# Layer 0 of a spectral network: the 64-channel spectra made from the 3 input channels inside the mode products

### What is the reference?

```python
def _spectral_conv(h, w1, w2):
    xf = jnp.fft.rfft2(h)
    top = jnp.einsum('bixy,ioxy->boxy', xf[:, :, :M1, :M2], w1)
    bot = jnp.einsum('bixy,ioxy->boxy', xf[:, :, -M1:, :M2], w2)
    of = jnp.zeros(xf.shape, dtype=xf.dtype)
    of = of.at[:, :, :M1, :M2].set(top)
    of = of.at[:, :, -M1:, :M2].set(bot)
    return jnp.fft.irfft2(of, s=(h.shape[-2], h.shape[-1]))
h = jnp.einsum('bhwi,ic->bhwc', x, fc0_w) + fc0_b
h = h.transpose(0, 3, 1, 2)
for l in range(LAYERS):
    sc = _spectral_conv(h, w1r[l] + 1j * w1i[l], w2r[l] + 1j * w2i[l])
    pw = jnp.einsum('bihw,oi->bohw', h, pw_w[l]) + pw_b[l][None, :, None, None]
    y = sc + pw
    ...
    h = jax.nn.gelu(y, approximate=False)
```

### What does the change do?

The separate stage goes, with its load, its store to `spectra` and the memset before it. The b phase of layer 0 now makes its own stationary operands. `x_spectra` is loaded into four groups of 8 rows on partitions 0, 32, 64 and 96, held in the idle tile `tok`. In each of the 32 steps TensorE does, after the 16 products of a row x, one round of four matmuls (each 32 x 128 stationary, 512 columns moving, one bank each) for a coming row; VectorE evicts two of these banks in one copy and ScalarE the other two, straight into `b_d`. That eviction puts the images innermost, so the stationary operand of a product is contiguous (`p (y x b)`) where it had a stride of 64 elements (`p (b y x)`). In layer 0 the products use banks 0 to 3 alone, where they alternated between 0 to 3 and 4 to 7, and banks 4 to 7 serve the rounds. The 4 MB loads of spectra go from layer 0. Layers 1 to 3 are as before.

```diff
-        x_done = sem("x_done", 1)
-        z_x = dma_sem("z_x", 1, 0)
-        z_mm = sem("z_mm", 8, 16, "tensor")
-        z_ev = sem("z_ev", 8, 8, "scalar")
-        z_st = dma_sem("z_st", 1, 16)
+        z_x = dma_sem("z_x", 4, 0)
+        z_mm = [sem(f"z_mm{g}", 4) for g in range(4)]
+        z_ev = sem("z_ev", 4)
+        z_ea = sem("z_ea", 4)
...
-        XN = NX // 4 * 2
+        x_part = tok.rearrange("p b t -> p (b t)")
...
-            loads += [(fc0x[4 * b:4 * b + 3, 64 * b:64 * b + 64], ins["fc0_w"]) for b in range(2)]
-            loads += [(fc0x[4 * b + 3:4 * b + 4, 64 * b:64 * b + 64], ins["fc0_b"].rearrange("(a c) -> a c", a=1)) for b in range(2)]
+            loads += [(fc0x[32 * g + 4 * r:32 * g + 4 * r + 3, 64 * r:64 * r + 64], ins["fc0_w"]) for g in range(4) for r in range(2)]
+            loads += [(fc0x[32 * g + 4 * r + 3:32 * g + 4 * r + 4, 64 * r:64 * r + 64], ins["fc0_b"].rearrange("(a c) -> a c", a=1)) for g in range(4) for r in range(2)]
...
-            sp.wait_ge(*x_done.at(0))
 
             x_pairs = ins["x"].rearrange("(q b) c n -> q (b c) n", b=2)
-            x_halves = x_spectra.rearrange("k r i (q b) m -> k q (r i) (b m)", q=2)
-            spectra_halves = spectra.rearrange("k p (q b) m -> k q p (b m)", q=2)
-
-            def start_load(it, buf, src):
-                sp.wait_ge(*z_mm.at(it - 2))
-                sp.sem_inc(sp_turns, 1)
-                sp.dma_start(arena[0:8, buf * HW:buf * HW + HW], src).then_inc(z_x.sems[buf], 16)
-
-            def start_store(it, buf, dst):
-                sp.wait_ge(*z_ev.at(it))
-                sp.sem_inc(sp_turns, 1)
-                o = 2 * HW + buf * HW
-                sp.dma_start(dst, arena[:, o:o + HW]).then_inc(z_st.sems[buf], 16)
-
-            for q in range(2):
-                start_load(q, q, x_halves[0, q])
-            with sp.Fori(0, NX // 4 - 1) as k:
-                for q in range(2):
-                    start_store(2 * k + q, q, spectra_halves[k, q])
-                    start_load(2 * k + (q + 2), q, x_halves[k + 1, q])
-            for q in range(2):
-                start_store(XN - 2 + q, q, spectra_halves[NX // 4 - 1, q])
-            for buf in range(2):
-                sp.wait_ge(*z_st.of(XN - 2 + buf, buf))
-                sp.sem_inc(sp_turns, 1)
+            x_quarters = x_spectra.rearrange("k r i (g b) m -> k g (r i) (b m)", g=4)
+
+            def load_x(k, buf):
+                for g in range(4):
+                    sp.dma_start(x_part[32 * g:32 * g + 8, 2048 * buf:2048 * buf + 2048], x_quarters[k, g]).then_inc(z_x.sems[buf], 16)
...
-                load_d(0, 0)
+                    load_d(0, 0)
+                else:
+                    load_x(0, 0)
                 load_w(1, 1)
-                load_d(1, 1)
+                if func is ACT.Gelu:
+                    load_d(1, 1)
+                else:
+                    load_x(1, 1)
                 with sp.Fori(0, NX // 8 - 1) as j:
                     for v in range(8):
                         store(8 * j + v, v % 2)
                         if v % 2 == 1:
                             load_w(4 * j + v // 2 + 2, v // 2 % 2)
-                        if v % 4 == 3:
+                        if v % 4 == 3 and func is ACT.Gelu:
                             load_d(2 * j + v // 4 + 2, v // 4)
+                        elif v % 4 == 3:
+                            for g in range(4):
+                                sp.wait_ge(*z_mm[g].at(2 * j + v // 4))
+                                sp.sem_inc(sp_turns, 1)
+                            load_x(2 * j + v // 4 + 2, v // 4)
...
-            pool.wait_ge(*a_f2e.at(XT - 1))
-            pool.memset(arena[:, 0:2 * HW], 0.0).then_inc(x_done.sem, 1)
+            pool.memset(x_part, 0.0).then_inc(s_zero.sem, 1)
...
-            pe.wait_ge(*x_done.at(0))
             pe.wait_ge(s_inputs.sem, INPUTS)
-            with pe.Fori(0, XN // 2) as j:
-                for u in range(2):
-                    it = 2 * j + u
-                    pe.wait_ge(*z_x.of(it, u))
-                    for n in range(8):
-                        pe.wait_ge(*z_ev.at(it - 1, n + 1))
-                        xt = arena[:, u * HW + n * BANK:u * HW + (n + 1) * BANK]
-                        pe.matmul(ps[:, n, :], fc0x[:, :], xt, start=True, stop=True).then_inc(z_mm.sem, 1)
+
+            def x_round(k, buf, r):
+                if r == 0:
+                    pe.wait_ge(*z_x.of(k, buf))
+                pe.wait_ge(*z_ev.at(k, r))
+                pe.wait_ge(*z_ea.at(k, r))
+                pe.sem_inc(pe_waits, 1)
+                for g in range(4):
+                    o = 2048 * buf + BANK * r
+                    pe.matmul(ps[:, 4 + g, :], fc0x[32 * g:32 * g + 32, :], x_part[32 * g:32 * g + 32, o:o + BANK],
+                              start=True, stop=True).then_inc(z_mm[g].sem, 1)
+
+            def b_first():
+                for r in range(4):
+                    x_round(0, 0, r)
+
+                def step_x(j, v, more):
+                    x = 8 * j + v
+                    if v % 4 == 0:
+                        pe.wait_ge(*z_ev.at(2 * j + v // 4))
+                        pe.wait_ge(*z_ea.at(2 * j + v // 4))
+                    pe.wait_ge(*b_wn.at(x))
+                    dv = b_d[v // 4].rearrange("p (y x b) -> p x y b", b=B, y=M2)
+                    wv = b_w[v // 2 % 2].rearrange("p (x r y o) -> p x y r o", x=2, r=2, o=C)[:, v % 2]
+                    for n in range(4):
+                        pe.wait_ge(*(b_ev if n % 2 == 0 else b_ea).at(x - 1, n // 2 + 1))
+                        for i in range(4):
+                            y = 4 * n + i
+                            mm = pe.matmul(ps[0:B, n, i * 128:i * 128 + 128], dv[:, v % 4, y], wv[:, y], start=True, stop=True)
+                        mm.then_inc(b_mm.sem, 1)
+                    if more:
+                        x_round(2 * j + v // 4 + 1, 1 - v // 4, v % 4)
+                with pe.Fori(0, NX // 8 - 1) as j:
+                    for v in range(8):
+                        step_x(j, v, True)
+                for v in range(8):
+                    step_x(NX // 8 - 1, v, v < 4)
...
                     a_phase(a_base(layer), NP, int(EXCHANGED[layer - 1]))
-                b_phase(layer)
+                    b_phase(layer)
+                else:
+                    b_first()
...
-            with act.Fori(0, XN // 2) as j:
-                for u in range(2):
-                    it = 2 * j + u
-                    act.wait_ge(*z_st.of(it - 2, u))
-                    for n in range(8):
-                        act.wait_ge(*z_mm.at(it, n + 1))
-                        o = 2 * HW + u * HW + n * BANK
-                        act.activation(arena[:, o:o + BANK], ps[:, n, :], ACT.Copy).then_inc(z_ev.sem, 1)
+            def x_evac(k, buf, r):
+                for g in (2, 3):
+                    act.wait_ge(*z_mm[g].at(k, r + 1))
+                act.activation(b_d[buf].rearrange("p (m g q b) -> p g q m b", g=4, q=4, b=8)[:, 2:4, r],
+                               ps[:, 6:8, :].rearrange("p g (b m) -> p g m b", b=8), ACT.Copy).then_inc(z_ea.sem, 1)
...
+                if func is ACT.Gelu:
+                    with act.Fori(0, NX // 2) as j:
+                        for u in range(2):
+                            b_evac(xbase + 2 * j + u, u, 4 * u)
+                else:
+                    for r in range(4):
+                        x_evac(0, 0, r)
+                    with act.Fori(0, NX // 8 - 1) as j:
+                        for v in range(8):
+                            b_evac(8 * j + v, v % 2, 0)
+                            x_evac(2 * j + v // 4 + 1, 1 - v // 4, v % 4)
+                    for v in range(8):
+                        b_evac(NX - 8 + v, v % 2, 0)
+                        if v < 4:
+                            x_evac(NX // 4 - 1, 1, v)
...
+            def x_evac(k, buf, r):
+                for g in (0, 1):
+                    dve.wait_ge(*z_mm[g].at(k, r + 1))
+                dve.tensor_copy(b_d[buf].rearrange("p (m g q b) -> p g q m b", g=4, q=4, b=8)[:, 0:2, r],
+                                ps[:, 4:6, :].rearrange("p g (b m) -> p g m b", b=8)).then_inc(z_ev.sem, 1)
...
```

More of the change, by code:

```diff
@@ L428, in _ @@
             sp.dma_start(a_y[0][0:B], x_src[2]).then_inc(a_ld.sems[0], 16)
-            sp.wait_ge(s_zero.sem, 9)
+            sp.wait_ge(s_zero.sem, 10)
             loads = [(pwb[64 * b:64 * b + 64, 0:LAYERS], ins["pw_b"]) for b in range(2)]
@@ L734, in b_phase @@
                         if v % 4 == 0:
-                            pe.wait_ge(*b_ld.of(layer * (NX // 4) + 2 * j + v // 4, v // 4))
+                            pe.wait_ge(*b_ld.of((layer - 1) * (NX // 4) + 2 * j + v // 4, v // 4))
                         pe.wait_ge(*b_wn.at(xbase + x))
@@ L1278, in _, with b_evac @@
             a_phase(0, XT, ACT.Identity)
-            with act.Fori(0, XN // 2) as j:
-                for u in range(2):
-                    it = 2 * j + u
```

(38 more changed lines are left out.)

### What did one profiled run look like?

How to read it: one execution, slowest core, us unless ns; L and a number is a source line. 1 busy time by engine, 2 the same in 40 slices (tenths; PEclk the granted TensorE clock), 3 DMA queues, 4 the chain that set the end, 5 groups by cost and what they waited for, 6 DMA issues and landing times.

```text
span 7988.5 us, 327405 instructions
## 1 busy us (share of the span) xinstructions
PE 6577.1 (82%) x142381; PEld 4228.3 (53%) x142381; DVE 4832.7 (60%) x6940; ACT 4343.7 (54%) x4449; POOL 492.7 (6%) x271
## 2 busy tenths in 40 slices
PE   6789978878888868888888788789887999977666
PEld 2777763348566633476666434676664333324444
DVE  1137779971677789914777799428776222235555
ACT  4136655531677755514777555227776888863333
POOL 0320000014000000041000000220000000000000
PEclk8899999999999989989999899989998999988888
DMA  5967769989899979898999899889997333330000
GB/s 201 317 236 273 275 255 308 313 283 323 339 385 375 382 274 313 294 315 315 382 380 384 298 314 313 293 289 391 381 384 306 138 145 140 143 89 4 4 4 4
DMA packets 476222, 2109.16 MB, mean 264 GB/s; under 512 B 63776, under 2 KB 261280, under 8 KB 379040
## 3 DMA queue, kind: packets, MB, share of 16 engines
q1 hardware_dynamic: 476064, 2106.71, 72.5%
HBM read 1295.00 MB, written 809.50 MB: 263 GB/s over the span
## 4 chain that ended last, share of the span: by engine, by line
issue 65%; PE 19%; POOL 5%; DMA 5%; ACT 4%; DVE 2%; ACTq 0%; SPq 0%; POOLq 0%; DVEq 0%
PE ps L843 5%; DMA arena<-field 4%; POOL arena L664 3%; POOL arena L663 2%; PE ps L767 2%; PE ps L852 2%; ACT arena L1256 2%; PE ps L774 1%; ACT arena L1339 1%; DVE arena L1694 1%; PE ps L859 1%; PE ps L791 1%; ACT arena L1318 0%; PE ps L743 0%; PE ps L880 0%
## 5 line engine op out<-in xcount | busy, mean ns | idle before, releaser
L1256 ACT ACTIVATE arena<-arena,norm 128x1024 f32<-128x1024 f32 x1024 | 1227.7, 1237 | 462.6 <-DMA arena<-field 461.9
L1318 ACT ACTIVATE arena<-ps,small 128x1024 f32<-128x1024 f32 x1024 | 1082.9, 1108 | 573.3 <-PE ps L774 519.1
L1634 DVE BATCH_NORM_STATS2 stats_ax<-arena 128x512 f32 (+1 forms) x2048 | 1263.5, 682 | 198.8 <-ACT arena L1318 198.7
L1263 ACT ACTIVATE arena<-arena,norm 128x1024 f32<-128x1024 f32 x784 | 910.9, 1234 | 712.0 <-DMA arena<-field 696.0
L743 PE MATMUL ps<-arena 128*128 128x128 f32 x4096 | 904.2, 389 | 180.7 <-DMA arena<-spectra 92.0
L774 PEld LDWEIGHTS ps<-cst,arena 32*64 32x64 f32 x65536 | 798.7, 133 | 442.6 <-issue 384.0
L767 PE MATMUL ps<-arena,pw 64*64 64x512 f32 x6144 | 817.0, 637 | 256.1 <-ACT arena L1318 246.3
L743 PEld LDWEIGHTS ps<-arena 128*128 128x128 f32 x4096 | 897.6, 312 | 190.2 <-issue 190.0
L1587 DVE STREAM_TRANSPOSE arena<-arena 128x1024 f32<-128x1024 f32 x784 | 907.0, 1228 | 26.2 <-ACT arena L1263 26.2
L774 PE MATMUL ps<-cst,arena 32*64 32x64 f32 x65536 | 847.3, 235 | 36.2 <-issue 36.2
L687 PE MATMUL ps<-arena,cst 64*32 64x512 f32 x6272 | 603.6, 601 | 312.2 <-DVE arena L1601 312.2
(11 more groups left out here) (321 smaller groups left out, 6125.3 us busy)
## 6 DMA issues: line engine op xcount, KB each, us to landing
arena<-field SPq DMA_DIRECT2D x448, 2048.0 KB, 9.2
field<-arena SPq DMA_DIRECT2D x256, 2048.0 KB, 12.4
arena<-spectra SPq DMA_DIRECT2D x32, 4096.0 KB, 16.7
products<-arena SPq DMA_DIRECT2D x128, 1024.0 KB, 6.3
arena<-products SPq DMA_DIRECT2D x256, 512.0 KB, 12.6
spectra<-arena SPq DMA_DIRECT2D x192, 512.0 KB, 3.9
spectra<-arena SPq DMA_DIRECT2D x16, 2048.0 KB, 7.1
arena<-in_wr SPq DMA_DIRECT2D x64, 512.0 KB, 7.4
```

What stands on the lines that cost most here:

```text
L1256: act.activation(v, v, func, bias=norm[:, 1:2], scale=norm[:, 0:1]).then_inc(s_h.sem, 1)
L1263: act.activation(a_x[buf][:, cols], a_y[buf][:, cols], func, bias=norm[:, 1:2], scale=norm[:, 0:1]).then_inc(a_h.sem, 1)
L1318: act.activation(c_o[1 - buf][:, o:o + 2 * BANK], ps[:, bank:bank + 2, :].rearrange("p a b -> p (a b)"), ACT.Identity, bias=layer_bias).th ...
L1634: dve.bn_stats(stats[:, (p - 1) * 8 + n, :], c_o[1 - buf][:, n * BANK:(n + 1) * BANK]).then_inc(c_bn.sem, 1)
```

### What were the times without the change?

| | us |
|---|---|
| median time of three runs | 7994.64 |
| time of the profiled execution | 7990.47 |
| its span in the trace | 7988.5 |
| TensorE busy | 6577.1 (82%) |
| weight loads of TensorE (overlap it) | 4228.3 (53%) |
| VectorE busy | 4832.7 (60%) |
| ScalarE busy | 4343.7 (54%) |
| GpSimd busy | 492.7 (6%) |

### What did the forecast say?

The prediction took the weights' loads to bound layer 0 at 6.6 us a row: 32 rows from 80 us end at 293 instead of 498, about 205 us saved, so 7790 us, range 7742 to 7840.

### Did it help?

The edit saved 2.5% of the run time.

The changed kernel took 7800.73 us (median of 4 runs, 7786.86 to 7806.27), the kernel before 7998.57 us in the same comparison. The ratio is 0.9752, with a 95% interval of 0.9734 to 0.977: about 198 us less.

What follows compares the result with a forecast made beforehand.

Steps and rivals of the forecast that it cites:

- The stage goes off the path: the first product at 80 us, 170 us gone.: Layer 0: without the separate stage and its 64 MB of traffic, the first product starts at 80 us instead of 250.
- With a contiguous stationary operand 16 products cost 3.9 us instead of 7.3, the round 1.2.: Layer 0, TensorE: with images innermost, products take 3.9 us and the round about 1.2, together 5.1 us a row.
- Evictions with a stride could make it slower.: Layer 0 rounds: strided 1024-element evictions of some 5 us each would give about 8010 us; chance of slower 0.03.
- The load of the weights lands sooner once the 4 MB loads are gone: 6.6 us a row.: Layer 0 weights: landing shortens from 8.5 to some 6 or 7 us, so a row costs 6.6 us, not 7.6.
- The sum of this step: Layer 0 weights: landing 8.5 us, GpSimd 3.8, evictions and issue about 3; 15 us for two rows, 7.6 a row.
- The sum: Layer 0: 32 rows from 80 us end at 293 instead of 498, about 205 us saved, giving 7790 us.
- its time at 5.1 us a row: Layer 0: the kernel's time if rows ran at TensorE's pace of 5.1 us, put at 7745 us.

### Why was the prediction right, and where it was right by luck?

**Main cause.** The 198 us come from the separate stage of layer 0 and its hand-over leaving the path. The kernel before with that stage left out, and its mode products untouched, took 7812.21 us against 8001.23: 189 us less. Its first product started at 82.9 us instead of 250.0, and its products took 248.2 us as before (248.0), so 167 of the 189 us are the earlier start. The whole change took 7800.73 (7998.57 before in its comparison); the 11 us between the two kernels are not clear of noise. What is left, the new layout, 32 MB fewer loads and the folded matmuls, ends the products only 3 us earlier (328.3 against 331.1 us).

**"The stage goes off the path: the first product at 80 us, 170 us gone."** Right in kind, 13 us off: the first product came at 93.4 us, 156.6 earlier. I gave the four first rounds of 32-row matmuls hardly any time, but they took 14.8 us (78.67 to 93.43). Each waits for the eviction of the one before, and runs at the lower clock level (granted clock 0.51) after TensorE was idle for 17.75 us: 2.09 us of matmuls instead of 1.14, and 1.22 us of eviction, with the hand-overs 3.6 to 4.0 us a round.

**"With a contiguous stationary operand 16 products cost 3.9 us instead of 7.3, the round 1.2."** Right: 3.84 and 1.14 us at the full clock. With the stride put back the products of a row took 7.26 us again. The median record of a weight load was 192 ns contiguous and 312 ns with the stride of 256 bytes. This fits what the Trainium skill says on the page "SBUF — State Buffer", section "Door 1: The DMA port swizzle": the memory is read in lines of 16 bytes, and each access that moves to another line pays; for float32 a stride is free up to four elements. Of strides only this one, of 64 elements, was run.

**"Evictions with a stride could make it slower."** They did not: the strided copy of 1024 elements took 1.22 us on VectorE and 1.02 on ScalarE, and just as long with the images outermost, where it is read and written in long runs.

**"The load of the weights lands sooner once the 4 MB loads are gone: 6.6 us a row."** This step failed. A row took 7.34 us (234.9 us for 32). From issue to GpSimd's start the load took 8.5 us, as before. The medians from issue to landing, in the kernel before (260 to 460 us, where the DMA engines were busy 96%) and in the changed one (85 to 300 us, 65%):

```profile
arena<-in_wi SPq DMA_DIRECT2D x13, 512.0 KB, 9.3
```
```profile
arena<-in_wi SPq DMA_DIRECT2D x13, 512.0 KB, 9.0
```

With 4 MB less to move every four rows the landing came 0.3 us sooner, where the forecast had 1.5 to 2.5. The page "DMA: Bandwidth & Descriptors" of the Trainium skill, section "Latency and other measured facts", says that a lighter load on the memory makes a transfer's fixed cost smaller. These landing times can't show it, since they hold the queueing too: with the weights issued ahead of the 1 MB store instead of behind it the median was 7.0 us (120 to 280 us). So part of what a load waits for is the store before it; the rest was not taken apart.

The sum of this step was also set up wrongly. It took the chain (wait, load, GpSimd's two steps) as 15 us for two rows. The weights have two buffers, so a buffer comes round once in four rows: the chain, plus the two rows that use it. With the chain at 15 us and rows of 4.84 us that is an estimate of 24.7 us for four rows, 6.2 a row, without any faster landing. With the input spectra loaded earlier, where only the chain of the weights is left, it was 16.6 + 10.8 = 27.4 us for four rows, and 6.5 us a row over the stage (208.7 us for 32). That the forecast of 6.6 fits this kernel is luck: the landing was put too short and the two rows were left out.

**What the prediction did not see.** It has no term for the loads of the input spectra. They are issued behind the store and the weights of the last row of a group, one row ahead of their use. From the end of that row to the round that needs them 15.4 us pass, and only one row lies between. Together with the weights' chain (15.0 us) this makes four rows 31.6 us long in the mean, against 19.4 us of TensorE's work. Issued three rows earlier, the products took 208.7 us instead of 234.9, so these 26 us are about what separates the measured 7.34 us a row from the forecast 6.6. With the weights also issued ahead of the store it was 198.2 us, and the kernel 7755.59 us.

**What the layout was worth.** With the stride put back into the changed kernel it took 7868.86 us, 68 more, so the faster products paid for the folded work: without them a row would have taken 9.65 us instead of 7.34. In the kernel before, the same contiguous read shortened the products only from 248.0 to 226.9 us, because its rows were held by the transfers as well: GpSimd waited for the weights, at a DMA share of 0.99, and TensorE for GpSimd (89.3 us instead of 22.4).

**The sum.** The forecast had the last products at 293 us (32 rows of 6.6 us from 80 us on make 291, and its time at 5.1 us a row comes to 7740, not 7745); they started at 328.3, 35 us later. That the time of 7790 us came out within 11 us all the same is luck, because the rest of the kernel was shorter too. From the last product to the end of the span it took 7490.5 us in the profiled run before and 7476.1 in the one after (7476.2 with the stage left out alone, 7490.4 with the contiguous read alone, 7457.5 to 7469.8 in the four variants of the changed kernel), and the medians differ by 198 us where the products end 170 us earlier. So the two kernels that keep the stage have the longest rest, but the six that lack it differ by 19 us among themselves with the same code there. Some 14 to 28 us of the gain lie in phases that the change does not touch. Runs of the kernel before alone spread from 7982 to 8013 us, and no run here tells whether this part is more than that; its cause stays open. Without it the kernel would have come out at about 7825 us, still inside the range of 7742 to 7840.

### What carries over to other kernels?

A stage that only rewrites data for the next one is worth its whole length plus its hand-over when it leaves the path; what it is folded into hides it only if that stage has room, and here the room came from a contiguous stationary operand. When an engine's step in a pipelined loop gets shorter, look next at each chain from "buffer free" to "data ready", and count the rows it has to hide behind: a load issued one row ahead for no reason but program order cost 26 us here. Where two chains take turns, test each alone and then both: the products got 26 us shorter with the input spectra earlier, 11 us with the weights ahead of the store, and 37 us with both, after which a third wait, on the stores, had come up.

### What did the runs show of the hardware that was not expected?

- The median landing of the second 512 KB load of the weights hardly followed the DMA traffic below full load: 9.3 us after its issue with the DMA engines 96% busy (kernel before), 9.0 at 65% (changed kernel), 9.3 at 55% (changed kernel with the stride put back), 10.0 at 81% (input spectra earlier). It was 13.1 us at a share of 0.99 (contiguous read in the kernel before) and 7.0 where the load was issued ahead of the store.
- A wait of 4 to 5 us on TensorE cost more than itself: the row after it took 5.2 to 6.6 us instead of 3.84. In the changed kernel TensorE was busy 180.4 of the 235.2 us, where 32 rows at 4.84 us would be 155.
- Four matmuls of 32 x 128 and 512 columns in the four row groups took 1.14 us together; in the separate stage of the kernel before a single one of 128 x 128 and 512 columns came every 0.86 us.
